# POOL waits for its indirect transfers to land after every eighth one

## The chip, the cores and the metric

The kernel runs on one core of one Trainium2 chip. The metric is the device time of one execution in microseconds (us). The engines are PE (TensorE), DVE (VectorE), ACT (ScalarE), POOL (GpSimd) and SP (SyncE). A gather or scatter with an index list (an indirect transfer) is issued by POOL: the instruction DMA_INDIRECT occupies POOL while it is prepared, the bytes are then moved by the 16 DMA engines, and a semaphore is raised when they have landed. An instruction goes through only when the semaphore values that it waits for are there, and what stands behind it on the same engine waits with it.

## The reference

The input is 8 images of 56 x 56 pixels with 64 channels, 25088 tokens. Three layers follow each other:

```
x = relu(sum over 32 paths of [1x1 conv 64->4, 3x3 conv 4->4, 1x1 conv 4->64, each with batch norm and relu] + x)
t = x + attention(layernorm(x))        # 8 heads, each token sees a 7 x 7 neighbourhood
t = t + moe(layernorm(t), edge_index)
```

In `moe` a graph attention over 262144 edges (pairs of source and destination among the first 16384 tokens) gives each token its gate: `e = leaky_relu(a_src[src] + a_dst[dst])`, a softmax of e over the edges of one destination, and the sum of `h[src] * alpha` for each destination. The two best of four experts are weighted by the gate, each expert being a two-layer net of 64, 128 and 64 channels with gelu.

## The kernel before, in words

The edges are packed into keys and sorted by destination during the first convolution, so that a segment (all edges of one destination) lies in a row. After that each edge needs the table row of its source: 20 numbers (16 of h, 4 of a_src), 80 bytes, from `table` in HBM. This row gather is the work around the change.

`build_program` runs phases one after the other. First the convolution, the attention and the table phase for images 0 to 5 (which hold all 16384 nodes). Then the same three phases for images 6 and 7, with the row gather going on beside them on POOL; then `edge_phase`, then `finish_phase`. At the end of a phase all engines meet, POOL clears the phase's semaphores (`clear`, L219), and all engines meet again.

`Gather` (L165 to L213) does the gather in 32 units of 64 indirect transfers. One transfer fetches 128 rows, one to each partition (10 KB). All 2048 have line L207. A unit fills one of four buffers `r_row` and counts up the semaphore `rows_in` of that buffer; after the 64 transfers of unit u, `store` waits until unit u - 1 has landed, writes it to `gathered` in HBM (L193, 640 KB) and loads the index list of unit u + 2 (L186, 32 KB). POOL does 4 units in the late convolution, 3 in the late attention, 1 in the late table phase, and the other 24 in `edge_phase`:

1. 8 units while DVE and PE count destinations (L1739, L1864), which gives `posi`, the place of each segment's first edge (L1757);
2. 128 indirect scatters of a_dst of each node to that place in `b_dram` (L1714), then a wait for all 128 and a small direct transfer (L1719);
3. the remaining 16 units.

The consumers of edge_phase work on 16 chunks, each of two units. SP loads a chunk's rows when both units have been stored (L1677, L1678) and `bsrc` from `b_dram` when all scatters have landed (L1670, L1672, L1694); DVE then scans the chunk (L1777 to L1806). The expert nets (PE L1876 and L1881, ACT L1832, DVE L1764) are interleaved with the chunks, three tiles to a chunk, in program order. `finish_phase` starts when all chunks are done; POOL gathers the segments' ends there (L2003).

What bounds each part is thus a matter of two clocks: POOL's, which issues one indirect transfer after another, and that of the other engines.

Of the kernel before, what the change touches and what calls it, by code (L numbers as in the profile page):

```python
# [45 lines left out]
def wait(eng, semaphore, value):  # L46

    if not isinstance(value, int) or value > 0:
        eng.wait_ge(semaphore, value)
# [90 lines left out]

FIRST_IMAGES = 6
UNIT = FC // 2
UNITS = 2 * NFC
CONV_UNITS, ATTENTION_UNITS, TABLE_UNITS, COUNT_UNITS = 4, 3, 1, 8
assert FIRST_IMAGES * H * W >= NODES
# [19 lines left out]
class Gather:  # L165
# [3 lines left out]
    def __init__(self, nc, ctx, lasting, table_dram, edge_dram, rows_dram):  # L169
        sb = lambda name, shape, dt=F32: ctx.enter_context(nc.sbuf_tensor(name, shape, dt))  # L170
        sem = lambda name: lasting.enter_context(nc.semaphore(name))
        self.table, self.edge, self.rows = table_dram, edge_dram, rows_dram
        self.row = [sb(f"r_row{i}", [128, UNIT, ROW]) for i in range(self.SLOTS)]
        self.list = [sb(f"r_list{i}", [128, UNIT]) for i in range(self.LISTS)]
        self.list_in = [sem(f"list_in{i}") for i in range(self.LISTS)]
# [4 lines left out]
    def part(self, unit):  # L180

        return unit // 2, slice(unit % 2 * UNIT, (unit % 2 + 1) * UNIT)

# [4 lines left out]
    def store(self, pool, unit):  # L188

        chunk, cols = self.part(unit)  # L190
        s = unit % self.SLOTS
        pool.wait_ge(self.rows_in[s], 16 * UNIT * (unit // self.SLOTS + 1))
        pool.dma_start(self.rows[chunk][:, cols, :], self.row[s][:]).then_inc(self.rows_out[s], 16)  # L193
        if unit + self.LISTS < UNITS:
            self.load_list(pool, unit + self.LISTS)

    def gather(self, pool, count):

        for unit in range(self.unit, self.unit + count):
            if unit == 0:  # L200
                for k in range(self.LISTS):
                    self.load_list(pool, k)
            s = unit % self.SLOTS
            pool.wait_ge(self.list_in[unit % self.LISTS], 16 * (unit // self.LISTS + 1))
            wait(pool, self.rows_out[s], 16 * (unit // self.SLOTS))
            for f in range(UNIT):
                pool.indirect_dma_start(out=self.row[s][:, f, :], out_offset=None, in_=self.table,  # L207
                                        in_offset=bass.IndirectOffsetOnAxis(ap=self.list[unit % self.LISTS][:, f:f + 1].bitcast(I32), axis=0)
                                        ).then_inc(self.rows_in[s], 16)
            if unit > 0:  # L210
                self.store(pool, unit - 1)
        self.unit += count
        if self.unit == UNITS:  # L213
            self.store(pool, UNITS - 1)

# [1367 lines left out]
def edge_phase(nc, io, rows, z_dram, adst_dram, digit_dram, edge_dram, node_dram, first_dram, b_dram, state_dram, y_dram):  # L1583
# [6 lines left out]
    with ExitStack() as ctx:  # L1590
# [56 lines left out]
        with nc.Block() as block:  # L1647
# [56 lines left out]
            @block.gpsimd  # L1704
            def _(pool):
                pool.memset(zeros[:], 0.0).then_inc(zeroed, 1)
                rows.gather(pool, COUNT_UNITS)
                pool.wait_ge(const_in, 48)
                pool.indirect_dma_start(out=b_first[:], out_offset=None, in_=adst_dram,
                                        in_offset=bass.IndirectOffsetOnAxis(ap=first_ix[:, 0:1], axis=0)).then_inc(b_gathered, 16)  # L1710
                pool.wait_ge(b_zeroed, 16 * NFC)
                pool.wait_ge(placed, 1)
                for t in range(128):
                    pool.indirect_dma_start(out=b_dram, out_offset=bass.IndirectOffsetOnAxis(ap=posi[:, 1, t:t + 1], axis=0),  # L1714
                                            in_=node_dst[:, t, :], in_offset=None,
                                            bounds_check=EDGES - 1, oob_is_err=False).then_inc(b_placed, 16)
                pool.wait_ge(b_placed, 16 * 128)
                pool.wait_ge(b_gathered, 16)
                pool.dma_start(b_dram.rearrange("(p x) h -> p x h", p=128)[:, 0, :], b_first[:]).then_inc(b_placed, 16)  # L1719
                rows.gather(pool, UNITS - rows.unit)  # L1720

# [567 lines left out]
```

## Time and profile before

| what | value |
|---|---|
| median of 3 runs | 5257.04 us (5255.47 to 5267.55) |
| the profiled execution | 5256.88 us, its span 5255.3 us |
| POOL | 2846.8 us busy, 54% of the span |
| PE, DVE, ACT | 3060.5, 3036.0, 1457.4 us busy |
| row gathers (L207) | 2048, 2011.3 us busy, mean 982 ns |
| scatters (L1714) | 128, 125.8 us busy, mean 983 ns |

The busy share is an average over phases with different limits, and an engine of 54% can still be the one that sets the time in half of them. The profile gives a DMA_INDIRECT the time that POOL spends on it, not the time until its bytes land. "issue" before an instruction is idle time in which it waited for nothing that the profile shows. The profiled execution lies 0.16 us from the median, so a sum made against it can be read against the runs as well.

### The profile page before, as it was taken

How to read it: one execution, taken by the hardware profiler on the slowest of the kernel's cores; microseconds unless marked ns; L12 is line 12 of the kernel's file. 1: busy time of each engine (PE TensorE's matmuls, PEld its weight loads, DVE VectorE, ACT ScalarE, POOL GpSimd, SP SyncE). 2: the span in 40 equal slices, each digit the busy share in tenths (PEclk: the TensorE clock that was granted, in tenths of full speed). 3: DMA queues.
4: the chain of work that ended last, by engine and by line, in shares of the span. 5: the costliest groups of instructions: out<-in, count | busy, mean ns of one | idle time of the engine just before them, and what ended most of it. 6: DMA issues, size and time to landing. Idle time of an engine off the chain costs nothing. (4 is left out here: it accounts for less than half of the span.)

```text
span 5255.3 us, 59387 instructions
## 1 busy us (share of the span) xinstructions
PE 3060.5 (58%) x16592; PEld 2172.2 (41%) x16592; DVE 3036.0 (58%) x4326; ACT 1457.4 (28%) x5681; POOL 2846.8 (54%) x3100
## 2 busy tenths in 40 slices
PE   2778787867999974886853444604998133311300
PEld 0344454437888862446742333403555022211200
DVE  5788878856999853445648999602443011110377
ACT  0233333336888820345630000001222000000100
POOL 1000000005666636757757777777777777777474
PEclk9778777767999956766865555555555555555555
DMA  6556555544555435754432111103343112221344
GB/s 159 80 81 92 88 83 81 82 69 88 102 103 103 89 110 91 106 93 77 90 65 70 23 17 22 31 7 101 118 129 94 44 37 59 54 48 35 118 146 145
DMA packets 613984, 424.69 MB, mean 81 GB/s; under 512 B 429931, under 2 KB 550683, under 8 KB 605995
## 3 DMA queue, kind: packets, MB, share of 16 engines
q1 hardware_dynamic: 418000, 245.57, 18.2%
q10 hardware_dynamic: 89403, 109.89, 11.8%
q0 software_dynamic: 106400, 67.29, 8.4%
q8 instruction: 56, 0.92, 0.1%
q14 instruction: 125, 1.02, 0.1%
HBM read 255.60 MB, written 166.26 MB: 80 GB/s over the span
## 5 line engine op out<-in xcount | busy, mean ns | idle before, releaser
L207 POOL DMA_INDIRECT r_row<-scratch_table,r_list x2048 | 2011.3, 982 | 717.3 <-issue 623.2
L1881 PE MATMUL f_psY<-f_w,f_hid 128*128 128x64 f32 x1568 | 347.3, 423 | 907.6 <-ACT f_hid L1832 907.6
L1881 PEld LDWEIGHTS f_psY<-f_w,f_hid 128*128 128x128 f32 x1568 | 338.1, 332 | 982.4 <-ACT f_hid L1832 938.4
L1081 POOL MEMSET a_wproj<- 128x128 f32 x1 | 0.2, 209 | 1157.6 <-POOLq L219 1157.6
L1739 DVE TENSOR_TENSOR i_hot<-f_psH,i_digit 128x1024 bf16<-128x1024 f32 x512 | 579.3, 1215 | 7.3 <-ACT f_psH L1820 7.3
L1202 ACT ACTIVATE prob<-psS,low 128x100 f32<-128x100 f32 x1568 | 512.5, 372 | 61.4 <-DVE low L1237 59.0
L555 PE MATMUL psH<-h,c_w 128*128 128x448 f32 x1008 | 513.5, 601 | 8.0 <-ACT h L668 4.4
L1777 DVE TENSOR_TENSOR_SCAN e_b<-e_edge,e_b,e_bsrc 128x128 f32<-128x128 f32 x64 | 25.8, 467 | 835.7 <-DMA e_bsrc<-scratch_b 835.7
L1136 PE MATMUL psS<-keys,q_exp 84*128 84x100 f32 x3136 | 417.0, 287 | 96.9 <-DMA keys<-in_kfeat 95.6
L896 DVE SCALAR_TENSOR_TENSOR acc<-psE,acc 128x896 f32<-128x896 f32 x392 | 425.3, 1085 | 75.3 <-PE psE L572 70.1
L572 PE MATMUL psE<-stack,c_w 75*128 75x448 bf16 x896 | 358.5, 445 | 173.0 <-DVE acc L896 145.5
L1864 PE MATMUL f_psH<-i_hot 128*128 128x128 bf16 x2048 | 264.8, 310 | 322.5 <-DVE i_hot L1739 322.5
L1136 PEld LDWEIGHTS psS<-keys,q_exp 84*128 84x128 f32 x3136 | 401.7, 207 | 100.9 <-issue 94.0
L1832 ACT ACTIVATE f_hid<-f_psH,f_b 128x512 f32<-128x512 f32 x196 | 129.4, 687 | 934.1 <-PE f_psH L1876 933.9
L1202 ACT ACTIVATION_READ_ACCUMULATOR prob<-psS,low 128x1 f32 x1568 | 369.0, 235 | 0.0
L1864 PEld LDWEIGHTS f_psH<-i_hot 128*128 128x128 bf16 x2048 | 197.3, 140 | 390.0 <-DVE i_hot L1739 390.0
L1876 PE MATMUL f_psH<-f_z,f_w 64*128 64x512 f32 x392 | 352.4, 1077 | 2.4 <-DVE i_posi L1757 2.4
L1764 DVE TENSOR_TENSOR f_y<-f_psY,f_b 128x1024 f32<-128x1024 f32 x49 | 59.6, 1217 | 418.0 <-PE f_psY L1881 418.0
L1237 DVE TENSOR_REDUCE low<-psS 128x5 f32<-128x500 f32 x336 | 212.9, 642 | 150.8 <-PE psS L1136 145.0
L555 PEld LDWEIGHTS psH<-h,c_w 128*128 128x128 f32 x1008 | 219.0, 218 | 140.1 <-issue 130.0
L1840 ACT ACTIVATE e_weight<-e_drop 128x1024 f32<-128x1024 f32 x16 | 16.9, 1056 | 921.1 <-DVE e_drop L1794 921.1
L1150 PE MATMUL psP<-a_ident,prob 128*100 128x128 f32 x1568 | 232.8, 291 | 40.9 <-ACT prob_t L1213 35.9
(289 smaller groups left out, 5511.1 us busy)
## 6 DMA issues: line engine op xcount, KB each, us to landing
stack<-scratch_parts ACTq DMA_DIRECT2D x504, 112.0 KB
r_row<-scratch_table,r_list POOLq DMA_INDIRECT x2048
val<-scratch_vpad SPq DMA_DIRECT2D x784, 35.0 KB
scratch_y<-f_y ACTq DMA_DIRECT2D x49, 512.0 KB
scratch_state<-e_state SPq DMA_DIRECT2D x16, 1536.0 KB
g_y<-scratch_y SPq DMA_DIRECT2D x24, 1024.0 KB
scratch_gathered<-r_row POOLq DMA_DIRECT2D x32, 640.0 KB, 3.3
e_row<-scratch_gathered SPq DMA_DIRECT2D x16, 1280.0 KB
```

The source lines that it names most:

```text
L207: pool.indirect_dma_start(out=self.row[s][:, f, :], out_offset=None, in_=self.table, in_offset=bass.IndirectOffsetOnAxis(ap=self.list[unit ...
L555: m = pe.matmul(psH2[:, 0:PIX].rearrange("p (y x) -> p y x", x=W), w2[:, tap, :], h1[:, ROWS * t + dy:ROWS * (t + 1) + dy, dx:dx + W], sta ...
L572: m = pe.matmul(psE[duo % 2][:, half, 0:PIX], w3[:, c, :], stack[third(n, t)][:, c, :], start=True, stop=True)
L896: dve.scalar_tensor_tensor(acc[:, third(n, t)], e, 0.0, acc[:, third(n, t)], ALU.max, ALU.add).then_inc(stt_done, 1)
L1136: m = pe.matmul(psS[bank][:, (blk - a) * KEYS:(blk - a + 1) * KEYS], q_exp[st.pair][:, par, blk].rearrange("k h m -> k (h m)"), keys[st.at ...
L1150: m = pe.transpose(psP[k % 2][0:KEYS, (blk - a) * 128:(blk - a + 1) * 128], prob[par][:, blk * KEYS:(blk + 1) * KEYS], ident[:])
L1202: m = act.activation(prob[par][:, blk * KEYS:(blk + 1) * KEYS], psS[bank][:, (blk - a) * KEYS:(blk - a + 1) * KEYS], ACT.Exp, bias=low[par ...
L1237: dve.tensor_reduce(low[par][:, a:b], psS[bank][:, 0:(b - a) * KEYS].rearrange("p (b k) -> p b k", k=KEYS), AX.X, ALU.min)\
L1739: m = dve.tensor_tensor(hot[g % 2][d][:], psI.unsqueeze(1).to_broadcast([128, HOT, 128]), digit[par][:, d, g * HOT:(g + 1) * HOT].unsqueez ...
L1864: m = pe.matmul(psC, hot[g % 2][1][:, c, :], hot[g % 2][0][:, c, :], start=False, stop=False)
L1876: pe.matmul(psH[e][:], w1[:, e, :], z[par][:], start=True, stop=True).then_inc(hid_ready, 1)
L1881: m = pe.matmul(psY[par][:, j, e * C:(e + 1) * C], hid[e][:, j * 128:(j + 1) * 128], w2[:, e, :], start=True, stop=True)
```

## The change

A constant BURST = 8 is added. In `Gather.gather`, behind every eighth of a unit's 64 row gathers, POOL waits until all row gathers of this unit so far have landed. In `edge_phase`, behind every eighth of the 128 scatters, POOL waits until all scatters so far have landed. Nothing else is touched; FIRST_IMAGES = 6 is what it was.

```
+BURST = 8
...
                                         ).then_inc(self.rows_in[s], 16)
+                if f % BURST == BURST - 1:
+                    pool.wait_ge(self.rows_in[s], 16 * (UNIT * (unit // self.SLOTS) + f + 1))
             if unit > 0:
                 self.store(pool, unit - 1)
...
                                             bounds_check=EDGES - 1, oob_is_err=False).then_inc(b_placed, 16)
+                    if t % BURST == BURST - 1:
+                        pool.wait_ge(b_placed, 16 * (t + 1))
                 pool.wait_ge(b_placed, 16 * 128)
```

## Rows read from the trace of the kernel before

**Rows 1.** Busy time by stretch: late convolution, attention, table, then edge_phase, finish_phase.
```profile
core 0: us, PE busy (x) PEld busy (x) DVE busy (x) ACT busy (x) POOL busy (x), PEclk, DMA share, GB/s
1996.00:2321.00 325.00, 243.69 (x803) 132.65 (x804) 146.71 (x183) 96.67 (x337) 246.92 (x262) 0.74 0.64 93
2378.00:2646.00 268.00, 216.19 (x1798) 202.07 (x1799) 170.04 (x295) 167.95 (x826) 209.75 (x198) 0.78 0.44 87
2774.00:3423.00 649.00, 315.11 (x2179) 228.59 (x2179) 585.68 (x526) 11.09 (x15) 493.18 (x528) 0.50 0.17 32
3424.00:3592.00 168.00, 0.00 (x0) 0.00 (x0) 0.00 (x0) 0.00 (x0) 125.98 (x129) 0.50 0.03 3
3593.00:4040.00 447.00, 382.41 (x1080) 253.88 (x1080) 182.36 (x345) 103.84 (x135) 346.70 (x340) 0.50 0.40 125
4040.00:4939.00 899.00, 254.94 (x720) 169.25 (x720) 120.51 (x226) 69.23 (x90) 686.10 (x717) 0.50 0.21 48
```
**Rows 2.** Waits, by engine, longest in total: who waited for whom.
```profile
SPq L1677 <- DMA scratch_gathered<-r_row: 980.5, 7, 163.2
SPq L1670 <- DMA scratch_b<-e_b_first: 229.3, 1, 229.3
DVE e_b L1777 <- DMA e_bsrc<-scratch_b: 835.7, 8, 188.6
POOL r_row L207 <- POOLq L219: 92.6, 2, 56.5
```
**Rows 3.** POOL over time: the end of the kernel's last row gathers.
```profile
start us, us, engine line op out<-in xcount [idle before <-releaser]
...
4934.95 0.94 POOL L207 DMA_INDIRECT r_row<-scratch_table,r_list  x1 [0.30 <-issue]
4936.20 0.94 POOL L207 DMA_INDIRECT r_row<-scratch_table,r_list  x1 [0.30 <-issue]
4937.14 0.59 POOL L193 DMA_DIRECT2D scratch_gathered<-r_row  x1
4938.82 0.57 POOL L193 DMA_DIRECT2D scratch_gathered<-r_row  x1 [1.09 <-DMA r_row<-scratch_table,r_list]
```
**Rows 4.** POOL over time: the first list loads and the first row gathers.
```profile
1993.19 1.71 POOL L186 DMA_DIRECT2D r_list<-scratch_edge  x3 [34.86 <-POOLq L219]
1996.37 1.03 POOL L207 DMA_INDIRECT r_row<-scratch_table,r_list  x1 [1.47 <-DMA r_list<-scratch_edge]
1997.70 0.98 POOL L207 DMA_INDIRECT r_row<-scratch_table,r_list  x1 [0.30 <-issue]
1998.99 0.94 POOL L207 DMA_INDIRECT r_row<-scratch_table,r_list  x1 [0.30 <-issue]
```
**Rows 5.** List loads (L186), issue to landing: first three, counting, convolution, attention, 3590 to 4040.
```profile
DMA to landing us min/median/max: 2.7/2.9/3.1
DMA to landing us min/median/max: 3.3/3.3/3.4
DMA to landing us min/median/max: 9.1/10.0/10.9
DMA to landing us min/median/max: 3.7/4.0/4.4
DMA to landing us min/median/max: 3.4/5.0/10.6
```
**Rows 6.** POOL over time at three phase ends: convolution, attention, table phase.
```profile
2320.60 0.60 POOL L186 DMA_DIRECT2D r_list<-scratch_edge  x1
2377.69 0.99 POOL L207 DMA_INDIRECT r_row<-scratch_table,r_list  x1 [56.49 <-POOLq L219]
...
2645.90 0.60 POOL L186 DMA_DIRECT2D r_list<-scratch_edge  x1
2682.64 0.99 POOL L207 DMA_INDIRECT r_row<-scratch_table,r_list  x1 [36.14 <-POOLq L219]
...
2764.73 0.59 POOL L186 DMA_DIRECT2D r_list<-scratch_edge  x1
2773.23 0.53 POOL L1706 MEMSET e_zeros<- 128x512 f32 x1 [7.91 <-POOLq L219]
```
**Rows 7.** Line L219 (all engines meet): SP's part in the same three phase ends.
```profile
L219 SPq DRAIN  x1: 7/7/7, 2371.5 to 2371.5; - x1
L219 SPq DRAIN  x1: 7/7/7, 2678.9 to 2678.9; - x1
L219 SPq DRAIN  x1: 7/7/7, 2771.1 to 2771.1; - x1
```
**Rows 8.** DVE over time: the end of the counting in edge_phase.
```profile
3364.78 0.29 DVE L1757 CAST i_posi<-i_pos 128x256 int32<-128x256 f32 x1
```
**Rows 9.** POOL over time: the scatters' last and what follows them.
```profile
3590.63 0.98 POOL L1714 DMA_INDIRECT scratch_b<-e_node_dst,i_posi  x1 [0.30 <-issue]
3593.03 0.59 POOL L1719 DMA_DIRECT2D scratch_b<-e_b_first  x1 [1.42 <-DMA scratch_b<-e_node_dst,i_posi]
3593.93 1.00 POOL L207 DMA_INDIRECT r_row<-scratch_table,r_list  x1 [0.30 <-issue]
```
**Rows 10.** POOL over time: an indirect transfer that had to wait for another.
```profile
4996.37 1.24 POOL L1996 DMA_INDIRECT scratch_state<-g_fixed,g_fix_ix  x1 [10.24 <-DVE g_fixed L2062]
5003.00 1.02 POOL L2003 DMA_INDIRECT g_sums<-scratch_state,g_end_ix  x1 [5.39 <-DMA scratch_state<-g_fixed,g_fix_ix]
```
**Rows 11.** Issue to landing: L1996, then the 128 gathers of L2003.
```profile
DMA to landing us min/median/max: 5.8/5.8/5.8
DMA to landing us min/median/max: 2.4/3.1/7.2
```
**Rows 12.** Line L207, all 2048 row gathers: duration in ns, min/median/max.
```profile
L207 POOL DMA_INDIRECT r_row<-scratch_table,r_list x2048: 940/944/3370, 1996.4 to 4936.2; - x187
```

More of the change, by code:

```diff
@@ L142 @@
 UNIT = FC // 2
+BURST = 8
 UNITS = 2 * NFC
@@ L209, in gather @@
                                         ).then_inc(self.rows_in[s], 16)
+                if f % BURST == BURST - 1:
+                    pool.wait_ge(self.rows_in[s], 16 * (UNIT * (unit // self.SLOTS) + f + 1))
             if unit > 0:
@@ L1716, in _ @@
                                             bounds_check=EDGES - 1, oob_is_err=False).then_inc(b_placed, 16)
+                    if t % BURST == BURST - 1:
+                        pool.wait_ge(b_placed, 16 * (t + 1))
                 pool.wait_ge(b_placed, 16 * 128)
```

## The prediction

> **What bounds the kernel now.** I read the busy time by stretch first [rows 1]. It is to show that no engine is full from 1996 us on, and that POOL is busy to 75 or 76% in every stretch in which it gathers. That 75% is a full POOL: a row gather keeps it 0.94 us and is followed by 0.30 us in which it waits for nothing that the profile shows [rows 3], so one gather costs 1.24 to 1.25 us, and 64 of them 80 us. So the question for each stretch is whether POOL or the others arrive last, and the waits answer it [rows 2]: in edge_phase SP waits 980.5 us for stored rows, 229.3 us for the scatters' end, and DVE 835.7 us for `bsrc`, which SP issues behind the row load. From 2774 us on, POOL's chain of issues sets the time up to 4939 us. In the three phases before, it is the other way round: POOL has finished its units and waits [rows 2, 6]. Its cover there isn't the whole idle time, since POOL clears the semaphores after all have met. From POOL's last issue to SP's arrival [rows 6, 7] it is 2371.5 - 2321.2 = 50 us in the late convolution, 2678.9 - 2646.5 = 32 us in the attention, 2771.1 - 2765.3 = 6 us in the table phase.
>
> **What one wait costs.** The change takes nothing away. It adds 8 waits to each of 32 units and 16 to the scatters. Behind the wait on POOL stand the next gather, and after a unit's last wait the store of the unit before and the next list load; behind those stands all of edge_phase. The nearest row is the store of the last unit, which waits for the kernel's last gather [rows 3]: that gather ends at 4937.14 and its landing lets the store go at 4938.82, 1.68 us after. Without a wait the next gather starts 0.30 us after the end. Whether these 0.30 us pass inside the wait or come on top, the trace of before doesn't show for row gathers, so the price in a quiet stretch is between 1.38 and 1.68 us. I take 1.4: the first gather of all started at 1996.37, its list was issued at 1993.19 and landed 2.7 to 3.1 us later, so that it started 0.1 to 0.5 us after the landing [rows 4, 5], which leaves little room for more. A unit's last wait costs 1.7, because the store behind it stood directly at the gather's end before [rows 3]. A quiet unit costs 7 x 1.4 + 1.7 = 11.5 us.
>
> The Trainium skill, "DMA: Bandwidth & Descriptors", section "Anatomy of one DMA — SWDGE (gpsimd) path", gives a GpSimd transfer a fixed 2.0 us plus its bytes at 436 GB/s, an estimate of 2.02 us from issue to landing for the 10 KB of a gather. The row differs: 0.94 + 1.68 = 2.62 us from issue to the release of the next instruction. By the page a wait would cost an estimated 2.02 - 1.24 = 0.78 us and the kernel would take about 5257 + 207 x 0.78 = 5418 us (207 being the waits of items 4 to 6 below); I go by the row.
>
> Where other transfers are under way a landing comes later. I see that from the list loads, which POOL issues on the same queue: median 3.3 us in the counting, 10.0 in the late convolution, 4.0 in the attention, 5.0 from 3590 to 4040 [rows 5], at DMA shares of 0.17, 0.64, 0.44 and 0.40 [rows 1]. The excess (6.7, 0.7, 1.7 us) is an upper end for a wait's, the lower end is nothing: a list load stands behind a 640 KB store and behind gathers that have piled up unhindered, and a wait empties that pile every 10 us.
>
> **The sum, stretch by stretch.**
>
> 1. Late convolution: 32 waits. Price between 1.4 and 1.4 + 6.7 = 8.1; I take a third of the excess, 3.6, an estimate: a pile that is emptied every 10 us is mostly a short one. 32 x 3.6 + 4 x 0.3 = 116, less the cover of 50: +66 (0 to +209).
> 2. Late attention: 24 waits at 1.4 + 0.7 = 2.1, and 1 for the unit ends, 51, less 32: +19 (+2 to +26). POOL now ends this phase too, so what a colder start costs PE is hidden.
> 3. Table phase: 11.5 - 6: +6 (+5 to +8).
> 4. Counting: 8 x 11.5 = +92 (64 x 1.38 to 64 x 1.68: 88 to 108). Nothing hides it: `posi` is there at 3365 [rows 8], POOL comes to the scatters at 3424.
> 5. Scatters: only 15 waits are new, the sixteenth stands before a wait for all 128. A direct transfer goes 1.42 us after the last scatter's end [rows 9], less 0.30 is 1.1, the lower end. An indirect transfer of this kind started at 5003.00, 0.8 us after a landing at 4996.37 + 5.8 [rows 10, 11]; were all of it on top, the price would be 1.9. I take 1.6: +24 (16 to 29).
> 6. The last 16 units: 16 x 11.5 = 184, less 1 because the last store now finds its rows landed: +183 (180 to 214).
> 7. Busy landings there: some 5 units, 40 waits, fall into the stretch up to 4040 (and what it becomes); two thirds of the excess of 1.7 give 44 (0 to 82 with 48 waits). Later, a chunk's row load and state store meet the first waits of every second unit: 12 (0 to 24, by the 7.2 - 2.4 of L2003 [rows 11] in 5 units). +56.
> 8. After a stop the first two gathers take 1.03 and 0.98 us instead of 0.94 [rows 4]. That would be 0.1 us for each of 207 waits in items 4 to 6, 0 to 21; I take +8.
>
> 66 + 19 + 6 + 92 + 24 + 183 + 56 + 8 = 454. The profiled execution took 5256.9 us, 0.2 below the median, so the sum against it holds for the runs: 5256.9 + 454 = 5711. finish_phase and everything before 1996 us stay. In short: 207 waits of 1.4 us and more stand where nothing covers them.
>
> **The rivals.**
>
> Quick and undisturbed landings: every wait costs what the quickest of the 128 gathers of L2003 gives [rows 11], 2.4 from issue, less 1.24: 1.16 us. Then convolution (37 of 50) and attention (28 of 32) hide theirs, the table phase costs 4, the counting 77, the scatters 16, the rest 152: 249, 5506 us. For it speaks that many waits are met in calm; against it rows 3, which are calm as well, and the median of 3.1 in L2003. The page above leans this way.
>
> The pile stays: in the convolution a wait costs as much as a list load, +209 instead of 66, and the excess in the last units counts in full, 82 + 24 instead of 56. 454 + 143 + 50 = 647, 5904 us. For it: the three list loads in the convolution agree within 9.1 to 10.9. Against it: a wait every 10 us lets each pile be met only once.
>
> Not slower: the queue kept short makes the gathers themselves quicker. Their mean is 982 ns where the median is 944 and the longest 3370 [rows 12], the mean in the table of the profile, 38 ns x 2048 = 78 us in all. If that went away wholly, it would pay for 207 waits of up to 0.38 us; from that price down the kernel isn't slower, and if a wait cost nothing it would stand at 5179. Against it: a wait can't pass before its landing (its value is the exact count of transfers up to this one), and the landing comes 1.68 us after the end [rows 3]. That the waits do nothing is excluded for the same reason.
>
> That the waits in the last units are hidden behind the consumers, with PE busy 382 of 447 us up to 4040 [rows 1], isn't a way out: those are the first eight chunks, already gathered, and what POOL loses meanwhile is missing at the ninth.
>
> **How the numbers follow.** My forecast's case, with prices near mine, holds 0.79 and reaches from 5600 (convolution hidden to two thirds, no excess later) to 5830 (convolution at 6 us a wait, some excess more). Below lie 0.05 for quick landings, above 0.14 for the pile, 0.02 for not slower. So the range is 5600 to 5830. A measurement of this kernel can tell some 0.3%, 16 us, from no change: faster 0.01, same 0.01, slower 0.98.
>
> **What would show it.** In the profile after: 8 idle times before L207 in each unit whose releaser is a landing of r_row, about 1.7 us each in the counting; the unit there 91 to 92 us long instead of 81; the scatters 192 us instead of 168; POOL's waits at the ends of convolution and attention gone, and the others waiting there instead; edge_phase some 360 us longer; finish_phase unchanged at 316 us. The prediction is wrong if idle times of 1.2 us or of 2.5 us stand in the counting, or if the convolution phase grows by less than 30 or more than 130 us.

## The result, and the profile after

The changed kernel takes 5750.6 us (median of 8 runs, 5734.65 to 5759.47), the kernel before 5255.6 us (8 runs): a ratio of 1.0938 with a 95% interval of 1.0923 to 1.0952, 495 us slower. The profiled execution has a span of 5744.7 us, 489.4 more than the 5255.3 of before. One new line stands ahead of the gathers and three ahead of the scatters and of the phase end: L207 is now L208, L1714 is L1717, L219 is L222.

POOL's waits of the kernel after, longest in total (who waited for whom, us in total, times, longest), to be held against [rows 2]:

```profile
POOL r_row L208 <- DMA r_row<-scratch_table,r_list: 535.7, 224, 11.1
POOL scratch_gathered L194 <- DMA r_row<-scratch_table,r_list: 67.3, 31, 10.0
POOL scratch_b L1717 <- DMA scratch_b<-e_node_dst,i_posi: 25.1, 13, 2.0
POOL r_row L208 <- POOLq L222: 21.7, 2, 12.0
```

Of the 256 gather waits 255 are in these rows, 224 before a gather and 31 before a store; the one that is missing is put down to "issue" (2.7 us). The idle time of the 255 is 603 us, the longest 11.1. The idle time at the phase ends has gone from 92.6 to 21.7 us.

A calm stretch first. POOL over time in the counting:

```profile
3112.94 0.94 POOL L208 DMA_INDIRECT r_row<-scratch_table,r_list  x1 [0.30 <-issue]
3114.19 0.94 POOL L208 DMA_INDIRECT r_row<-scratch_table,r_list  x1 [0.30 <-issue]
3116.85 0.94 POOL L208 DMA_INDIRECT r_row<-scratch_table,r_list  x1 [1.72 <-DMA r_row<-scratch_table,r_list]
3118.10 0.95 POOL L208 DMA_INDIRECT r_row<-scratch_table,r_list  x1 [0.30 <-issue]
...
3128.09 0.94 POOL L208 DMA_INDIRECT r_row<-scratch_table,r_list  x1 [1.55 <-DMA r_row<-scratch_table,r_list]
```

The last gather of eight ends at 3115.13, the next starts 1.72 us later where it was 0.30: 1.42 us a wait. The store of [rows 3] started 1.68 us after its gather's end; were the 0.30 us on top of a landing, it would be 1.98 here. So they pass inside the wait. Over the 64 waits of the counting the idle time is 1.73 us on average. And the gather behind the stop takes 0.94 us, not more.

Then the late convolution, where the price is another one. POOL and the issues of ACT over time, the last column the idle time and who ended it; nine `stack` loads at a time, 112 KB each, open a tile of the convolution:

```profile
2123.25 0.94 POOL L208 DMA_INDIRECT r_row<-scratch_table,r_list  x1 [9.41 <-DMA r_row<-scratch_table,r_list]
...
2131.99 0.94 POOL L208 DMA_INDIRECT r_row<-scratch_table,r_list  x1 [0.30 <-issue]
2142.86 0.94 POOL L208 DMA_INDIRECT r_row<-scratch_table,r_list  x1 [9.93 <-DMA r_row<-scratch_table,r_list]
```
```profile
2123.46 3.45 ACTq L694 DMA_DIRECT2D stack<-scratch_parts  x9
2136.39 0.35 ACTq L687 DMA_DIRECT2D scratch_parts<-h2p  x1
2144.74 3.40 ACTq L694 DMA_DIRECT2D stack<-scratch_parts  x9
```

A tile is 21.3 us. POOL issues eight gathers in 10 us, stands still for 10, and starts the next eight shortly before the next tile's loads (0.2 and 1.9 us here, at most 3 in the others). The waits of 9 to 11 us follow on each other like this, twelve in a row, of which the first ends at 2065 us and the last at 2284; the others of this stretch are 1.5 to 2.2 us, but for one of 4.9 and one of 10.0 right behind the twelve.

Where the 489 us are, from the first row gather of a stretch to that of the next (both kernels' timelines of POOL, as in [rows 4, 6, 9]; the scatters start at 3424.5 and 3663.0):

| stretch | before | after | more | forecast |
|---|---|---|---|---|
| late convolution | 381.3 | 495.5 | 114 | 66 |
| late attention | 304.9 | 318.6 | 14 | 19 |
| late table phase | 91.4 | 104.5 | 13 | 6 |
| counting, 8 units | 650.5 | 745.5 | 95 | 92 |
| scatters | 169.4 | 194.6 | 25 | 24 |
| last 16 units, to the last gather | 1342.3 | 1567.3 | 225 | 183 + 56 + 8 = 247 |
| behind the last gather | 319.1 | 319.9 | 1 | 0 |

These are 487 us; the other 2 lie before the first gather, whose place wanders between 1996 and 2007 us from one execution to another in kernels that are alike up to there. For that reason the experiments below are read by stretches as well as by their medians.

### The profile page after: what moved, and what is told of

Its sections match the earlier page's. It is cut to its first block and busy times, and to the rows that moved or that the text cites. A ratio compares the mean times of both kernels' runs of the same rounds, so it can differ in the third digit from the quotient of the medians.

```text
span 5744.7 us, 59419 instructions
## 1 busy us (share of the span) xinstructions
PE 3065.8 (53%) x16592; PEld 2179.4 (38%) x16592; DVE 3035.7 (53%) x4326; ACT 1457.8 (25%) x5681; POOL 2842.7 (49%) x3100
## 5 line engine op out<-in xcount | busy, mean ns | idle before, releaser
L208 POOL DMA_INDIRECT r_row<-scratch_table,r_list x2048 | 2007.5, 980 | 1117.0 <-issue 558.1
```

## The experiments

Ten kernels ran, in three groups; within a group all share the runs of the kernel before (median 5259.7, 5261.0 and 5250.4 us). A "stretch" is read from the profiled execution, between the same points as in the table above.

**Waits in edge_phase alone.** The condition of the gathers' wait becomes

```
if f % BURST == BURST - 1 and unit >= 8:
```

> The change with the row gathers' waits in edge_phase alone (24 of 32 units) and all scatter waits; the eight units of the late convolution, attention and table phase are as before. Landing theory (a wait costs the time from the gather's end to its landing, less the 0.30 us that passes anyway, and it costs it in full where POOL is the last): the stretches of the changed kernel's trace add up, 95 + 25 + 226 = 346 us over the kernel before, about 5602 us. Rival, that a lateness made in the earlier phases also slows edge_phase (other buffers late, transfers colliding otherwise): clearly less than 346 us here, 300 or below.

Measured: 5610.5 us, ratio 1.0667 (1.0649 to 1.0685), + 351 us. By stretches + 95, + 25, + 225; the three late phases are within 3 us of what they were, and the first gather starts 10 us later. What the last 24 units and the scatters cost doesn't depend on what happened to the first eight.

**Waits in the late convolution alone.**

```
if f % BURST == BURST - 1 and unit < 4:      # gathers
if False:                                    # scatters
```

> Waits behind each eighth row gather in the four units of the late convolution alone, nothing else. In-step theory (the waits put the bursts of eight in step with the convolution's tiles of some 20 us, so that each burst is issued into the busy half of a tile and waits some 10 us): the phase ends some 112 us later as in the changed kernel, about 5368 us, with ten waits or more of 8 to 11 us in a row. Rival, a pile as in the list loads before, unrelated to the rhythm: waits scattered between 1.4 and 10 us, and a sum nearer to the forecast +66 us.

Measured: 5384.6 us, ratio 1.0241 (1.0224 to 1.0258), + 125 us, the stretch 503.0 instead of 381.3. Here too the long waits come in a row, fourteen of 8.6 to 11.2 us, and the others are short. Four of the fourteen:

```profile
2145.17 0.94 POOL L208 DMA_INDIRECT r_row<-scratch_table,r_list  x1 [10.16 <-DMA r_row<-scratch_table,r_list]
2165.39 0.94 POOL L208 DMA_INDIRECT r_row<-scratch_table,r_list  x1 [10.53 <-DMA r_row<-scratch_table,r_list]
2186.14 0.94 POOL L208 DMA_INDIRECT r_row<-scratch_table,r_list  x1 [11.08 <-DMA r_row<-scratch_table,r_list]
2206.49 0.94 POOL L208 DMA_INDIRECT r_row<-scratch_table,r_list  x1 [10.66 <-DMA r_row<-scratch_table,r_list]
```

They are 20.2 to 20.8 us apart, about a tile. The in-step theory holds as a description, and the time came out 16 us above its 5368; what makes it costly was still to be found.

**Waits behind the scatters alone.** The gathers' condition becomes `if False:`.

> Waits behind each eighth scatter alone. Landing theory: 15 new waits of 1.92 us of idle time where 0.30 were, + 24 us, about 5280 us. Rival, that the consumers (DVE, PE) catch up what the scatters lose: 0 to 10 us.

Measured: 5289.8 us, ratio 1.0063 (1.0046 to 1.008), + 30 us, the stretch of the scatters 194.6 instead of 169.4. The stretch of the last units is 4 us shorter and the one behind the last gather 2 us longer, so next to nothing is caught up.

**As many waits, one burst late.** Bursts of eight count up two semaphores by turns, and the wait behind burst k is for burst k - 1:

```
+        self.rows_odd = [sem(f"rows_odd{i}") for i in range(self.SLOTS)]
...
-                                        ).then_inc(self.rows_in[s], 16)
+                                        ).then_inc((self.rows_in, self.rows_odd)[f // BURST % 2][s], 16)
                 if f % BURST == BURST - 1:
-                    pool.wait_ge(self.rows_in[s], 16 * (UNIT * (unit // self.SLOTS) + f + 1))
+                    k = f // BURST - 1
+                    if k >= 0:
+                        pool.wait_ge((self.rows_in, self.rows_odd)[k % 2][s], 16 * (UNIT // 2 * (unit // self.SLOTS) + BURST * (k // 2 + 1)))
```

> As many waits between the row gathers as in the change (7 of 8 in each unit), but each for the eight gathers before the last eight, which have landed long before in calm stretches; a second semaphore per buffer makes the wait exact. No scatter waits. Landing theory: next to nothing outside the busy stretches, 0 to +15 us over the kernel before. Rival, that a waiting instruction itself (the break in what POOL takes up ahead) is what costs: 224 waits at 0.5 us or more, +100 us or more.

Measured: 5257.1 us, ratio 0.9995 (0.9985 to 1.0004). 224 waits cost nothing. Of the 2048 gathers 2039 start behind an idle time of at most 0.9 us that is put down to no landing (us in total, times, longest):

```profile
POOL r_row L210 <- issue: 621.9, 2039, 0.9
```

A waiting instruction between the gathers is free; what costs in calm is that POOL stands still until the queue is empty. In the late convolution the four units did take 9 us more (332 instead of 324, from the first gather's start to the last one's end), and the cover there hides it.

**The late convolution with 4 and with 16 in place of 8.** Otherwise as the second experiment.

```
BURST = 4        # and 16
```

> As the run with waits in the late convolution alone, but behind each fourth row gather: 64 waits instead of 32. In-flight theory (in the busy part of a tile, some 15 of 21 us, the queue lands a gather in about 2.2 us, in the calm part in 0.7; what costs is that no pile is left for the calm part, so some 8 to 10 gathers land in a tile instead of 16, at most eight or at most four in flight alike): about + 120 us over the kernel before, near the run with eight. Rival, a price for each wait (5.5 us on average with eight): 64 x 5.5 less 44 us of cover, + 300 us.

> As the run with waits in the late convolution alone, but behind each sixteenth row gather: 16 waits. In-flight theory: sixteen in flight leave a pile for the calm part, no row of 10 us waits, 16 waits of some 4 us, less 44 us of cover: + 20 us. Rival, a price for each wait as with eight (5.5 us, of them a row of 10 us): 88 less 44, + 44 us.

Measured: with four 5454.5 us, ratio 1.0362 (1.0346 to 1.0378), + 193 us; with sixteen 5290.8 us, ratio 1.0055 (1.0039 to 1.0071), + 30 us. The rival's price for each wait is out for four (+ 300). For sixteen nothing is decided: + 30 lies halfway between + 20 and + 44. In POOL's own time, before any cover is taken off, the four units last 324 us without waits and 394, 488 and 556 with sixteen, eight and four, which is 4.4, 5.1 and 3.6 us a wait. The + 120 were too little as well, and I had put eight to ten gathers to a tile. What counts is seen best in a window of equal length inside the busy convolution, 2050 to 2290 us. The row gathers that POOL issued in it (duration in ns min/median/max), of the kernel before, the late-burst kernel above, sixteen, eight, four:

```profile
L207 POOL DMA_INDIRECT r_row<-scratch_table,r_list x190: 940/944/1367, 2049.5 to 2288.9; - x190
```
```profile
L210 POOL DMA_INDIRECT r_row<-scratch_table,r_list x183: 938/944/1370, 2050.1 to 2289.7; - x183
```
```profile
L208 POOL DMA_INDIRECT r_row<-scratch_table,r_list x143: 938/944/1322, 2049.8 to 2285.4; - x143
```
```profile
L208 POOL DMA_INDIRECT r_row<-scratch_table,r_list x95: 938/944/1088, 2049.8 to 2276.9; - x95
```
```profile
L208 POOL DMA_INDIRECT r_row<-scratch_table,r_list x76: 938/944/1200, 2049.2 to 2289.0; - x76
```

190 gathers in 240 us are 17 in a tile of 21.3 us, as fast as POOL can issue. With eight it is 8.4 in a tile, one burst, with four 6.7, with sixteen 12.7.

**The late convolution, a wait behind each fourth gather for all but the last four.** The late-burst kernel with BURST = 4 and `and unit < 4`.

> Late convolution alone: behind each fourth row gather a wait for all but the last four, so that at most eight are in flight as in the change, but the queue is never emptied. In-flight theory, strict form (eight in flight at most is what costs, since the calm part of a tile then finds no pile): near the run with waits for all of each eight, + 80 us or more. Rival, emptying theory (what costs is that POOL stands still until the queue is empty and issues the next burst into the next tile's loads): most of it goes away, 0 to + 30 us.

Measured: 5281.1 us, ratio 1.0058 (1.0038 to 1.0078), + 31 us. In the same window:

```profile
L210 POOL DMA_INDIRECT r_row<-scratch_table,r_list x138: 938/944/1285, 2050.2 to 2289.0; - x138
```

Both kernels have at most eight gathers in flight, but for the start of a unit, where this one has up to twelve. Where the queue is emptied each time it is 95 in the window and + 122 us on the stretch (503.0), where the last four needn't have landed it is 138 and + 32 us (413.6). The strict form of the in-flight theory, + 80 or more, falls. But of both numbers the same 44 us of cover are off. POOL's own time for the four units (first gather's start to last gather's end, 324 us without waits) tells more:

| in flight at most | queue not emptied | queue emptied each time |
|---|---|---|
| 16 | 332 (as many waits, one burst late) | 394 (BURST = 16) |
| 8 | 400 (this run) | 488 (BURST = 8) |
| 4 | not run | 556 (BURST = 4) |

With sixteen the limit alone costs 9 of 70 us and the emptying the rest; with eight the limit costs 76 of 164, nearly half, and the emptying 88. So both count beside these loads, and the limit the more the lower it is. The split is a rough one, since a kernel that empties also has fewer in flight on average.

**Waits in the one unit of the table phase alone.** `and unit == 7`, no scatter waits.

> Waits in the one unit of the late table phase alone, 8 of them. The changed kernel's trace shows POOL in a DRAIN of some 6 us at the end of each phase, with all others waiting for it. If so the table phase had no cover at all in the kernel before: + 11 to 13 us. Rival, the cover of 6 us that the prediction counted: + 6 us.

Measured: 5275.4 us, ratio 1.0021 (1.0008 to 1.0034), + 14 us. The interval (+ 4 to + 18) doesn't separate 12 from the rival's 6, the stretch does: 104.8 instead of 91.4, + 13.4. Idle times behind the unit (line L222, then the phase's start) are what they were, 7.87 us against 7.91 in [rows 6], though POOL ends later:

```profile
2784.55 0.59 POOL L187 DMA_DIRECT2D r_list<-scratch_edge  x1
2793.01 0.53 POOL L1709 MEMSET e_zeros<- 128x512 f32 x1 [7.87 <-POOLq L222]
```

So POOL was already last there. The trace of the changed kernel shows what it does in that time, at the end of its late convolution (all engines meet; duration in ns, start). SP is there at 2364.4, POOL's DRAIN begins at 2481.7, with its last store and list load still under way, takes 6.36 us, and the others go on at 2488.2:

```profile
L453 SPq DRAIN  x1: 7/7/7, 2364.4 to 2364.4; - x1
L453 POOLq DRAIN  x1: 6362/6362/6362, 2481.7 to 2481.7; - x1
L453 SPq EVENT_SEMAPHORE  x1: 17/17/17, 2488.2 to 2488.2; - x1
```

The SP row of [rows 7] that I took for its arrival at the end of the table phase is the second meeting, behind this. In the kernel before SP's first one there was at 2732.8, and it was released at 2771.0, when POOL's DRAIN (2751.7 + 19.18) had ended:

```profile
L1425 SPq DRAIN  x1: 7/7/7, 2732.8 to 2732.8; - x1
L1425 POOLq DRAIN  x1: 19183/19183/19183, 2751.7 to 2751.7; - x1
L1425 SPq EVENT_SEMAPHORE  x1: 17/17/17, 2771.0 to 2771.0; - x1
```

How long the DRAIN lasts behind POOL's last issue isn't fixed. In the kernel before it ends 5.6 us after that issue in the table phase, 6.0 in the attention and 11.3 in the convolution. What is the same is the distance from the landing of POOL's last transfer: that list load takes 9.1 us at the end of the convolution before, from 2320.60 to 2329.7, and the DRAIN ends at 2332.5; in the changed kernel it takes 3.4 us, from 2481.83 to 2485.2, and the DRAIN ends at 2488.0.

```profile
L450 POOLq DRAIN  x1: 24950/24950/24950, 2307.6 to 2307.6; - x1
DMA to landing us min/median/max: 9.1/9.1/9.1
DMA to landing us min/median/max: 3.4/3.4/3.4
```

At the three late phase ends of all twelve traces, 36 in all, this distance is 2.7 to 3.3 us.

**No wait, but two more units into the early phases.** In the kernel before:

```
-CONV_UNITS, ATTENTION_UNITS, TABLE_UNITS, COUNT_UNITS = 4, 3, 1, 8
+CONV_UNITS, ATTENTION_UNITS, TABLE_UNITS, COUNT_UNITS = 5, 4, 1, 8
```

> The kernel before, without any added wait, but with five of the 32 units in the late convolution and four in the late attention (before: four and three), two fewer in edge_phase. Cover theory (44 us of POOL's idle time in the convolution and 26 us in the attention can be used, a unit takes 81 us, and each unit that leaves edge_phase shortens it by 81 us): 2 x 81 - (81 - 44) - (81 - 26) = 70 us faster, about 5187 us. Rival, that edge_phase is as much bound by its consumers (DVE, PE, the state stores): no faster than 5230 us.

Measured: 5201.8 us, ratio 0.9884 (0.9869 to 0.99), 59 us faster than the kernel before. The stretches: convolution + 37, attention + 60, the last units (14 instead of 16) - 157, together - 60. Convolution and edge_phase go as expected within 5 us. The attention costs 5 more: a unit takes 89 us there in the kernel before (first gather to first gather) and not the 81 that I put. POOL's idle time at the two phase ends falls to the drain and the clearing:

```profile
POOL r_row L207 <- POOLq L219: 21.4, 2, 11.7
```

This version is 1.2% faster than the kernel before, and it shows whose clock counts in the last units: two units fewer on POOL take 157 us out, of the 162 that they cost it.

**The whole change with 16 in place of 8.**

> The change with 16 in place of 8: half the waits everywhere. From the stretches measured: late convolution + 30 (its own run), attention + 5, table phase + 7 (half of its own run), counting 32 waits x 1.4 + 8 x 0.3 = 47, scatters half of 30, 15, the last units 64 x 1.4 + 5 and half the busy excess of 43, 116: 220 us over the kernel before, about 5480 us. Rival, that the price of a wait grows with what is in flight (16 instead of 8), so that half the waits cost as much as all: + 400 us or more.

Measured: 5434.6 us, ratio 1.0354 (1.0328 to 1.038), + 184 us, 36 less than forecast; the rival's + 400 is out. The stretches are + 23, + 6, + 6, + 46, + 12 and + 82. Counting, scatters and table phase are half of what they are with eight. The last units are little more than a third (82 of 225), where 116 were forecast: the idle time at a wait is 1.71 us there on average, as in the counting (1.68), while with eight it is 2.04 against 1.73. So the busy excess is all but gone with sixteen. The convolution is a fifth (23 of 114), but with the 44 us of cover put back it is 67 of 158.

## Why the prediction was right

It said 5711 us in a range of 5600 to 5830 and slower with 0.98; 5750.6 us it is. The increase was forecast as 454 and is 495 by the medians, 489 in the trace. The mechanism was the forecast one, waits for a landing that nothing covers; that the sum came so near is in part luck, since the late convolution was put 48 us too low and the last 16 units 22 us too high. Point by point:

- **What bounds the kernel**: right. POOL's chain of issues sets the time from the end of the late attention on. Waits in edge_phase alone cost 351 us, and its three stretches grow by 345; two units fewer in it take 157 us out of it. The shares were misread by a little: in [rows 1] POOL is busy to 75 to 78%, not 75 or 76, in the stretches in which it gathers.
- **The quiet price of 1.4 us**: right, 1.42 in the rows above; 8 x 11.5 = 92 us for the counting stand against 95. The rival of quick landings (1.16) would have given 77. The estimate by the Trainium skill, "DMA: Bandwidth & Descriptors", section "Anatomy of one DMA — SWDGE (gpsimd) path", of 0.78 us a wait and about 5418 us disagrees with the trace: from issue to the release of the next gather it is 0.94 + 1.72 = 2.66 us in calm, not 2.02, and the kernel took 5750.6 us.
- **Item 8, the slower gathers behind a stop, + 8**: wrong. They take 0.94 us; the 1.03 and 0.98 of [rows 4] belong to gathers behind a direct transfer or at a phase's start. The kernel's gathers have the same median of 944 ns as before.
- **The scatters, 1.6 us each**: right, 1.92 - 0.30 = 1.62.
- **The last 16 units, 247**: 225. The busy excess was put at 56 and came out at 225 - 183 = 42; the other 8 are item 8.
- **The attention, + 19**: + 14, by two errors that offset each other. The 24 waits cost 40 us (POOL's units from 268.8 to 308.9 us), 1.7 each and not 2.1; the cover was 26 us and not 32.
- **The cover at the phase ends**: wrong by 6 us each time, the step that counted all of POOL's time up to SP's row in [rows 7] as free. Those rows are the second meeting. In the convolution and the attention SP's first one is only 0.2 to 0.3 us earlier, and what was left out is POOL's DRAIN, 5.6 us behind its last issue in the changed kernel. In the table phase SP had been there since 2732.8 and the row showed POOL's own DRAIN, so that there was no cover at all: + 13 instead of + 6, and so it is in the run with waits in that phase alone.
- **Item 1, the late convolution, + 66**: + 114, the term that was mis-sized most. POOL's four units take 483 us there instead of 325, 4.9 us a wait and not 3.6, less 44 us of cover and not 50. The sentence behind the 3.6, "a pile that is emptied every 10 us is mostly a short one", had it the wrong way round. A landing can be told by the counts of the buffer's semaphore, 16 to a gather (up to 1% of them are missing in the traces). In the kernel before a gather lands 2.1 us after the one before it in the busy part of a tile (2122.4 to 2134.8 us, six) and 0.7 us in the calm part (2136.0 to 2142.1, nine), while POOL issues one each 1.25 us. So without waits the pile grows in the busy part and is landed in the calm one, at no cost to POOL. With the waits POOL stands still from 10 us after the loads on, and the next eight are issued as the next loads begin. In the tile of 2123 us its eight land from 2127.4 to 2142.6, 2.2 us apart. The last three of them come at 2139.3, 2141.3 and 2142.6, at a place of the tile where the kernel before lands one each 0.7: few are left to land there, and those come no faster. The runs with 4, 8, 16, with late waits of four and of eight have 76, 95, 143, 138 and 183 gathers in 240 us against 190: fewer the lower the limit, and fewer with the emptying.

What stays open: that it is the convolution's loads that slow the landings is read from the two keeping step; no run changed those loads. Why the last three of eight land no faster in the calm part isn't shown either. And the convolution's others were done 9 us earlier in the changed kernel (SP at its first meeting at 2364.4 instead of 2371.3, with everything 2.4 us late). The other traces bear that out: counted from the end of the phase before, SP is there after 402 to 410 us in the seven kernels with waits in the late convolution, and after 410 to 414 in the five without. Fewer gathers beside their loads is the obvious reading, but the order isn't that of the number of gathers (409 us with 76 of them in the window, 404 with 138, 410 with 183). In the changed kernel it has no part in the time, since POOL came last.

The forecast rivals: the pile case (5904) took the list loads' 10 us for every wait; thirteen waits of 32 were like that, so it was right for the middle of the phase and wrong for its ends. Gathers that get quicker are excluded: their mean is 980 ns after and 982 before.

## What to carry to other kernels

A wait for all that is in flight costs the issuing engine the landing time each time, here 1.4 us in calm, and it is paid in full wherever that engine's issues are the chain; the same number of waits, each for the eight before the last eight, costs nothing. Beside a periodic load the price isn't a landing but the lost overlap: a queue that may pile up works the pile off in the calm part, one that is emptied every eight falls in step with the busy part, and a limit of eight without emptying still cost POOL half as much (76 us against 164). And idle time of an engine at a barrier is cover only less what the engine must still do there, here a drain that lasts until some 3 us after its last landing, and the clearing; what is left can be filled with work from the bound phase, which gained 59 us.

## What was not expected of the hardware

- A gather landed up to three times slower beside the convolution's loads (2.1 us against 0.7 in the kernel before), though the DMA engines were 0.64 busy on average over that stretch [rows 1]. That fits the Trainium skill, "DMA: Bandwidth & Descriptors", section "SWDGE vs HWDGE vs iDMA", by which a DMA engine takes turns between its internal queues, and the transfers issued by POOL and those issued by SP and ACT feed different ones; the trace shows the slowing, not the turns.
- The bursts kept in step with the tiles for twelve tiles on end, without anything in the program that ties them, and for fourteen with the waits in the convolution alone. With sixteen they didn't: two waits of 11.3 us stand alone among others of 1.5 to 8.9.
- POOL's DRAIN at the ends of the three late phases is 6.36, 6.36 and 6.19 us in the changed kernel, each time with a 640 KB store and a list load just issued. It outlasts the landing of the last transfer by 2.7 to 3.3 us, in all twelve traces, so where landings are slow it is longer. That it waits for the landing is an inference from these distances.
